# Two layers of cross attention: order of the waits in front of o, and one unit's o in plain fp32

## What was changed

Three things are done. In front of every o product the wait for qT_lo now comes last, behind the waits for raw_lo and p_hi. Unit 2, the first layer's unit of the second batch, makes o from the unsplit context and probabilities in fp32, by halves of three chunks, each half waiting for its own normalisation; p_hi and p_lo of that unit are not made, which shifts the counts of the later ones by one. And on VectorE the second inverse of that unit's sums comes before the fold of the key bias (`fold_c(1, 2)`) rather than behind it.

```diff
+        def in_whole(u):
+            return u.j is None and u.u == 2
...
 def o_product(u, l):
...
                     pe.wait_ge(raw_loaded[u.slot][l], u.turns(16))
+                o = oq_bank[l][:, 0:T]
+                if in_whole(u):
+                    if l == 0:
+                        pe.wait_ge(part_loaded[u.slot], u.turns(16))
+                elif u.layer == 0 or u.first:
+                    pe.wait_ge(raw_lo_done, u.batch(LC, l + 1))
+                if l == 0 and not in_whole(u):
+                    pe.wait_ge(p_hi_done, u.n(add=-2))
                 if u.at(1).real:
                     pe.wait_ge(qT_lo_done, u.n(1, 2, l - 1))
                 elif u.past(-1):
                     pe.wait_ge(r_taken, u.n(-1))
-                o = oq_bank[l][:, 0:T]
-                if u.layer == 0 or u.first:
-                    pe.wait_ge(raw_lo_done, u.batch(LC, l + 1))
-                if l == 0:
-                    pe.wait_ge(p_hi_done, u.n(add=-1))
-+                if in_whole(u):
+                    for half in range(2):
+                        if l == 0:
+                            pe.wait_ge(probs_done, u.n(m=2, add=half - 1))
+                        for c in range(half * HALF, (half + 1) * HALF):
+                            ins = nc.tensor.matmul(o, raw[0:MP, u.slot, c, cols], probs[0:MP, u.par4, c, :], start=(c == 0), stop=(c == MC - 1))
+                else:
+                    for c in range(HALF):
+                        nc.tensor.matmul(o, raw_hi[...], p_hi[...], ...)
+                        nc.tensor.matmul(o, raw_lo[...], p_hi[...], ...)
+                    if l == 0:
+                        pe.wait_ge(probs_done, u.n(m=2))
+                    for c in range(HALF, MC):
+                        nc.tensor.matmul(o, raw[...], probs[...], ...)
+                    if l == 0:
+                        pe.wait_ge(p_lo_done, u.n(add=-2))
+                    for c in range(HALF):
+                        ins = nc.tensor.matmul(o, raw_hi[...], p_lo[...], ...)
...
              xT_lo_part(b0, 1)
+            invert_sum(a1, 1)
             fold_c(1, 2)
-            invert_sum(a1, 1)
             q_lo(b0, 0)
             dot(b0, 0)
             dot(b0, 1)
             q_lo(b0, 1)
-            probs_hi(a1)
             xT_lo_part(a2, 0)
...
 def probs_lo(u):
-                if not u.real or u.first and u.layer == 0:
+                if not u.real or u.first and u.layer == 0 or in_whole(u):
                     return
-                pool.wait_ge(p_hi_done, u.n(add=-1))
+                pool.wait_ge(p_hi_done, u.n(add=-2))
```

More of the change, by code:

```diff
@@ L754, in o_product @@
                     pe.wait_ge(r_taken, u.n(-1))
-                o = oq_bank[l][:, 0:T]
-                if u.layer == 0 or u.first:
-                    pe.wait_ge(raw_lo_done, u.batch(LC, l + 1))
-                if l == 0:
-                    pe.wait_ge(p_hi_done, u.n(add=-1))
[L760 to L770, removed]
+                if in_whole(u):
+                    for half in range(2):
[5 more added lines that the diff above has]
+                    for c in range(HALF):
+                        nc.tensor.matmul(o, raw_hi[0:MP, u.slot, c, cols], p_hi[0:MP, c, :], start=(c == 0), stop=False)
+                        nc.tensor.matmul(o, raw_lo[0:MP, u.slot, c, cols], p_hi[0:MP, c, :], start=False, stop=False)
+                    if l == 0:
+                        pe.wait_ge(probs_done, u.n(m=2))
+                    for c in range(HALF, MC):
+                        nc.tensor.matmul(o, raw[0:MP, u.slot, c, cols], probs[0:MP, u.par4, c, :], start=False, stop=False)
+                    if l == 0:
+                        pe.wait_ge(p_lo_done, u.n(add=-2))
+                    for c in range(HALF):
+                        ins = nc.tensor.matmul(o, raw_hi[0:MP, u.slot, c, cols], p_lo[0:MP, c, :], start=False, stop=(c == HALF - 1))
                 if l == R_HALF:
```

## The computation

```python
q = x @ Wq + bq;  k = ctx @ Wk + bk;  v = ctx @ Wv + bv
w = softmax((q @ k.T) / sqrt(512), axis=queries)      # over the 224 queries, not the keys
y = w @ v + x
x = (y - mean(y)) * rsqrt(var(y) + 1e-6) * gamma + beta
```

## The kernel as it stood

| | |
|---|---|
| median of 3 runs | 986.85 us (985.58 to 987.5) |
| the profiled execution | 987.87 us, span 986.0 us |
| TensorE matmul (PE) busy | 965.6 us, 98% |
| TensorE weight load (PEld) busy | 911.4 us, 92% |
| VectorE (DVE) busy | 866.6 us, 88% |
| ScalarE (ACT) busy | 741.5 us, 75% |
| GpSimd (POOL) busy | 713.8 us, 72% |
| granted TensorE clock | 0.999 |
| PE idle before L761 (first products of o), waiting for p_hi | 3.2 us, 2 times |
| PE idle before L779 (row sums), waiting for GpSimd's psum | 1.0 us, once |
| three chunks of o in fp32 (L766), start to start | 0.98 us (67.03 to 68.02) |

### One profiled run, no edit

One profiled execution on the slowest core, in us unless ns is written; L12 is line 12 of the kernel. 1 busy time (PEld: TensorE's weight loads), 2 busy tenths in 40 slices (PEclk: granted clock), 3 DMA queues, 4 the chain that ended last, 5 costly groups with the idle time before them and its releaser, 6 DMA issues.

```text
span 986.0 us, 25209 instructions
## 1 busy us (share of the span) xinstructions
PE 965.6 (98%) x7186; PEld 911.4 (92%) x7186; DVE 866.6 (88%) x2603; ACT 741.5 (75%) x2068; POOL 713.8 (72%) x650
## 2 busy tenths in 40 slices
PE   7989999999999999999999999999999999999996
PEld 6878999999999999999999999999999999999985
DVE  4889989899889998898989888989989898999877
ACT  2557777878877877877777887787787777788764
POOL 0255777778787778777777878777878777887874
PEclk9999999999999999999999999999999999999999
DMA  7653445543444554444554444454344455444101
GB/s 222 168 98 82 97 86 111 120 102 85 105 96 94 113 107 88 100 101 86 110 116 88 98 102 90 99 116 105 84 105 99 88 110 114 95 96 104 40 24 45
DMA packets 362872, 98.35 MB, mean 100 GB/s; under 512 B 308648, under 2 KB 346696, under 8 KB 362824
## 3 DMA queue, kind: packets, MB, share of 16 engines
q1 hardware_dynamic: 360280, 96.98, 44.4%
q10 hardware_dynamic: 2544, 0.80, 0.4%
HBM read 83.06 MB, written 14.68 MB: 99 GB/s over the span
## 4 chain that ended last, share of the span: by engine, by line
PE 91%; DVE 1%; ACT 1%; issue 1%; DVEq 0%; ACTq 0%
PE oq_bank L766 14%; PE score_bank L735 8%; PE score_bank L740 8%; PE score_bank L736 8%; PE pv_bank L801 6%; PE pv_bank L803 6%; PE pv_bank L810 6%; PE oq_bank L712 6%; PE oq_bank L707 5%; PE oq_bank L708 5%; PE oq_bank L761 5%; PE oq_bank L762 4%; PE oq_bank L770 4%; PE t_bank L664 2%; PE oq_bank L777 1%; PE t_bank L686 1%
## 5 line engine op out<-in xcount | busy, mean ns | idle before, releaser
L1047 ACT ACTIVATE probs<-probs,neg_max 125x224 f32<-125x224 f32 x378 | 178.0, 473 | 84.2 <-DVE neg_max L1481 83.4
L735 PE MATMUL score_bank<-qT_hi,cT_hi 128*125 128x224 f32 x768 | 197.1, 283 | 1.1 <-ACT qT_hi L1039 0.6
L736 PE MATMUL score_bank<-qT_hi,cT_lo 128*125 128x224 f32 x768 | 188.4, 271 | 0.0
L1884 POOL TENSOR_TENSOR p_lo<-probs,p_hi 125x672 fp32r<-125x672 f32 x61 | 99.9, 1637 | 105.9 <-DVE p_hi L1517 105.9
L766 PE MATMUL oq_bank<-probs,raw 125*128 125x224 f32 x732 | 159.4, 354 | 0.0
L1069 ACT ACTIVATE probs<-probs,rsum 125x224 f32<-125x224 f32 x378 | 150.9, 472 | 1.4 <-DVE rsum L1501 1.4
L735 PEld LDWEIGHTS score_bank<-qT_hi,cT_hi 128*125 128x125 f32 x768 | 144.8, 189 | 2.6 <-ACT qT_hi L1039 1.3
L740 PE MATMUL score_bank<-qT_lo,cT_hi 128*125 128x224 f32 x768 | 147.1, 273 | 0.0
L1481 DVE CUSTOM_DVE_ANT_0 probs<-score_bank,d_row 125x224 f32<-125x224 f32 x384 | 138.5, 380 | 8.4 <-PE score_bank L740 4.5
L1982 POOL TENSOR_TENSOR y_out<-z,gamma_row 112x512 f32<-112x512 f32 x60 | 77.1, 1305 | 93.9 <-ACT z L1114 93.9
L736 PEld LDWEIGHTS score_bank<-qT_hi,cT_lo 128*125 128x125 f32 x768 | 144.9, 189 | 0.0
(11 more groups left out here) (167 smaller groups left out, 2758.8 us busy)
## 6 DMA issues: line engine op xcount, KB each, us to landing
cb<-in_ctx_dram SPq DMA_DIRECT2D x248, 92.0 KB
x<-in_x_dram SPq DMA_DIRECT2D x32, 448.0 KB, 3.9
xb<-in_x_dram SPq DMA_DIRECT2D x124, 112.0 KB, 2.7
out_dram<-y_out SPq DMA_DIRECT2D x31, 448.0 KB, 5.1
raw<-in_ctx_dram SPq DMA_DIRECT2D x32, 375.0 KB
raw<-in_ctx_dram SPq DMA_DIRECT2D x64, 187.5 KB
cb<-in_ctx_dram SPq DMA_DIRECT2D x124, 3.5 KB
y<-in_L_xattn_Wq_dram SPq DMA_DIRECT2D x2, 512.0 KB, 5.2
```

Source lines behind the costliest of these rows:

```text
L735: nc.tensor.matmul(o, cT_hi[:, u.slot, l, cols], qT_hi[:, l, :], start=(l == 0), stop=False)
L736: nc.tensor.matmul(o, cT_lo[:, u.slot, l, cols], qT_hi[:, l, :], start=False, stop=False)
L1047: ins = act.activation(probs[0:MP, u.par4, c, :], probs[0:MP, u.par4, c, :], ACT.Exp, bias=neg_max[0:MP, u.par4, c:c + 1], scale=-1.0, acc ...
L1884: pool.tensor_tensor(p_lo[0:MP, :, :], probs[0:MP, u.par4, 0:HALF, :], p_hi[0:MP, :, :].bitcast(F32), ALU.subtract).then_inc(p_lo_done, 1)
```

## Expected

The prediction took TensorE, 98% busy, to bound the kernel, with gains only where it stands still: 2.5 us in the opening plus 4.5 us in the turns, 7 us, from 986.85 to 980.0 us, between 975.5 and 984.8 us.

## Timing with the edit

The kernel now needs 0.82% less time.

The kernel after takes 978.62 us (median of 4 runs, 978.43 to 979.46) against 987.17 us (4 runs, 985.58 to 987.73) for the kernel before: a ratio of 0.9918, with a 95% interval of 0.9900 to 0.9935. That is 8.5 us, or 0.8%.

A forecast was written before the change was run, and what follows sets the result against it.

The forecast's parts named there:

- The opening: Second batch's first unit: fp32 o by halves starts at about 63.8 us instead of 66.30 us, gaining 2.5 us.
- the moved inverse: VectorE in the opening: gives nothing by itself, as the six normalisations ran back to back.
- The gap in each turn: Before o in every two-unit turn: query's wait last removes 0.16 of 0.21 us, in about 28 turns, 4.5 us.
- VectorE's chain for that unit: The next unit's chain after the opening, which TensorE meets later: moves by little more than 2 us.
- GpSimd's row sums: Opening: come in time, as GpSimd has no low part to make first; TensorE stood 1.0 us for them.
- The way to the other side: Turn's other o: one more wait loses 0.12 us per turn, 3.4 us; ends at 989 us; slower by over 0.2%: 0.05.

## Review

### Why the prediction was right

The prediction was 980.0 us, 7 us below before; the measured medians are 987.17 and 978.62 us, 8.5 us apart. The main cause is that TensorE, 98% busy, stood still in two places, and both gaps were closed or cut short. The turns of the hardware loop give 3.9 us: the kernel before with only the order of the waits changed took 983.22 us against 987.15 us. The opening gives 3.8 us: with only the fp32 unit and the moved inverse the kernel took 983.36 us.

- **The gap in each turn: right in kind, near in total partly by luck.** It was forecast that putting the wait for the query's low part last removes 0.16 us in about 28 turns, 4.5 us. Only the 22 turns of the hardware loop had the gap; each of them lost 0.18 us, 4.0 us in all. The count was too high and the size too low, and the two errors offset each other in part. The turns written out had an even spacing before the change, and two turns in the middle of the loop were taken for all. The prediction also took the order in the source for what the engine does. The compiled program sets it: in the loop two instructions stood between the wait for the query's low part and o's first product (0.31 us from the low part's end to the weight load), while outside it the waits were packed two to an instruction with none between (0.12 us). With one between it took 0.17 to 0.23 us, with two made of constant waits outside the loop 0.33 us. The kernel before with no loop at all took 981.37 us with the old order, and all its turns lasted 28.94 us.
- **The opening: the estimate of 2.5 us was near.** Counted from the first transposes of x, the first b unit's o starts 2.83 us earlier. The forecast held that VectorE's chain for that unit, which TensorE meets next, moves by little more than 2 us; its rounded probabilities come 2.8 us earlier (62.47 instead of 65.27 us from the same point). TensorE's wait for them grew from 0.35 to 0.80 us, which is why the gaps closed before it do not count in full. Starting with the first half of the probabilities is worth 0.5 to 1 us of the gain (the kernel took 979.61 us when o waits for both halves, against 978.65 us). GpSimd's row sums come in time, as forecast.
- **The missing term: the clock.** The wait of 2.8 to 2.9 us in the opening cost more than itself in most executions. In nine of 15 timed executions of before the mean granted clock is 0.994 to 0.996, and two more with 0.997 can be of either kind; a trace of such a case shows it at 0.50 (1.2 GHz) from 64 to 70 us, which delays the first b unit's o by 1.8 us. With idle transposes put into that wait the kernel before took 986.17 us against 987.25 us, 1.1 us less, with an interval that just reaches no difference. The profiled execution of before was one without the dip, so its rows could not show this.
- **What is left.** Near the end VectorE is idle for 0.46 us in front of one of its last instructions before the change and for 0.10 us after it, which gives 0.35 us for a reason that no run shows. 4.0 + 2.8 + 1.1 + 0.35 us make 8.3 of 8.5 us; the rest is within the spread of the runs. The forecast of 7 us had neither this nor the clock in it, and the range of 975.5 to 984.8 us covered both.
- **The moved inverse gives nothing**, as forecast: 978.65 us with it put back.
- **The way to the other side did not come about.** It was feared that one more wait behind the rounded probabilities would delay the b unit's o. Its load still follows 0.34 us after the start of the last query products, with the rounded probabilities' end 0.26 us before it.

### What to carry to other kernels

Where one wait regularly ends last in front of an engine's next work, it should be carried by that work's own first instruction or by the one directly in front of it. Read the compiled queue to see whether it is, because the compiler packs and reorders waits, differently inside a hardware loop than outside, and here even differently in the two turns of the loop's body. And a wait on TensorE like the one of 2.9 us here should be priced with what the clock does after it: look at the mean granted clock of all timed executions, not only at the profiled one.

### What the runs showed of the hardware

- Each instruction between the wait that ends last and the product that it holds up costs about 0.1 us: from the release to the weight load it took 0.06 to 0.13 us with none, 0.17 to 0.23 us with one and 0.31 to 0.37 us with two. Whether it only waits for something long met (0.23 us with one) or computes a register as well (0.23 us) made no difference.
- The way back of the hardware loop costs about 0.14 us (29.08 against 28.94 us in every second turn): written out, the kernel after went from 978.62 to 977.19 us, and a program with all 32 batches written out showed no cost of fetching.
- A wait of TensorE of 2.83 us in the same place was followed by the half clock in one trace (before with all turns written out: 0.50 from 64 to 70 us) and not in another (before: 1.00 throughout).
- The opening's length varies by 2 us between executions of the same work: the first transposes of x started at 14.8 to 17.2 us in the traces here. They started latest where the clock rose latest (clock up at 8.7 us and transposes at 15.0 us with the order alone, 14.0 and 17.2 us in before). Parts of a kernel are better compared from a common point behind this.
